# First layer of the preceding unit ahead of the wait for gathered rows, and older layers between the contractions of the last unit

## The chip, the cores and the metric

The kernel runs on one core of one Trainium2 chip. The metric is the device time of one execution in microseconds (us), as a median of several runs; lower is better.

## The reference, cut to what matters

```python
e = stack([tbl_0[ids[:, 0]], ..., tbl_15[ids[:, 15]]], axis=1)      # (2048, 16 tables, 16)
A  = repeat(r_x0, 16, axis=1)                                       # r_x0 is (2048, 39, 16)
Bm = repeat(e, 39, axis=2).reshape(2048, 16 * 39, 16)
z  = einsum('bnh,bnd,nk,khd,kd->bkh', A, Bm, alpha, w, hv)          # (2048, 16, 16)
h  = concatenate([z.reshape(2048, 256), dense_ctx], axis=1)         # (2048, 272)
h  = maximum(h @ W_top1 + b_top1, 0)                                # 512 wide
h  = maximum(h @ W_top2 + b_top2, 0)                                # 256 wide
y  = h @ W_top3                                                     # (2048, 1)
```

All of it is float32. Ten of the sixteen tables are gathered row by row from memory; the six small ones are looked up with one-hot matmuls in a prologue.

## The kernel before, in words

The batch of 2048 rows is cut into eight steps of 256. The last step is cut again into two halves of 128, so the main part has nine units: units 0 to 6 are 256 columns wide, units 7 and 8 are 128 wide. Unit 8 is called `LAST` in the code. In the narrow units a matmul has 128 columns and a DVE product 1024 elements a partition, half of what the others have.

Each engine has a program of its own, written out by hand in order, and the engines meet only at semaphores. For one unit u:

- POOL (GpSimd) issues one indirect DMA for each gathered table and each 128 rows, 160 in all, in order of the batch, into `e_nat` (L304). Unit u waits for all gathers of its step; in the last 128 rows the ten gathers are split into three groups with a semaphore each.
- PE turns the gathered rows (`transpose_e`, L553; in unit 8 three pieces, `transpose_last`, L562). ACT copies the result from a scratch bank into `e_t` (L386, L387; L390 in unit 8).
- PE spreads `e_t` and the looked-up small tables over 128 partitions in three passes (`spread_e(u, c)` for c = 0, 1, 2, all L583).
- DVE multiplies the spread values with the x operand: five products a unit, two for c = 0, two for c = 1, one for c = 2 (L487). They go into four buffers in turn.
- PE contracts each product with the folded weights (`contract(k, u)` for k = 0 to 4, L596) into one bank, which ACT copies to `z` (L371) once all five are in.
- The three dense layers of a unit run during the unit that follows: `first_layer(0)` and `first_layer(1)` (two halves of W_top1, L609, L610, L612), `second_layer` (L622), `third_layer` (L631). ACT empties each from its scratch bank (L393, L394; L397, L398; L404).
- In units 0 to 4 PE also turns the x operand of three units ahead (`transpose_x`, L511, L513). ACT copies it to `x_t`; SP's queue stores it to memory and loads it back, broadcast over partitions, as three loads of 1 MB each (`load_x`, L248).

Four scratch banks go round in the order of a list, `USES`, which `uses_of(u)` builds. PE fills the banks and ACT empties them in that same order, so the order of the calls on PE and the order in `uses_of` belong together. `first_layer` of unit u-1 waits for `z` of unit u-1. `transpose_e(u)` waits for the gathers, and everything behind it on PE waits with it.

Of the kernel before, what the change touches and what calls it, by code (L numbers as in the profile page):

```python
# [91 lines left out]
LAST = len(UNITS) - 1  # L92
# [4 lines left out]
assert set(E_WINDOWS[0][:4]) == set(LAST_GATHERS[0]) and all(c > 0 for c in meets([10, 11, 12, 7, 8])) and meets([14]) == [2]  # L97


def uses_of(u):  # L100
    layers = [(name, u - 1) for name in ("a0", "a1", "b")] if u > 0 else []
    y = [("y", u - 1)] if u > 0 else []
    if u < LAST:
        x = [(name, u + X_AHEAD) for name in XPARTS] if u + X_AHEAD < STEPS else []
        return [("eT", u)] + layers + x + y
    if u == LAST:
        return [("e0", u)] + layers + [("e1", u)] + y + [("e2", u)]
    return layers + y

PRO_USES = [(name, s) for s in range(X_AHEAD) for name in XPARTS]
USES = PRO_USES + [use for u in range(LAST + 2) for use in uses_of(u)]


def interaction_tower(nc, T, out):
    with ExitStack() as ctx:
        def sb(name, shape, dt=F32):
            return ctx.enter_context(nc.sbuf_tensor(name, shape, dt))
# [63 lines left out]
        y = sb("y", [1, 2, W])  # L183
# [137 lines left out]
        def _(act):  # L321
# [101 lines left out]
            for u in range(LAST + 2):  # L423
                if u > 0:
                    copy_z(u - 1)
                for name, of in uses_of(u):
                    empty(name, of)
# [63 lines left out]
        def _(pe):  # L491
            def fill(name, s):
                k, before = scratch(name, s)
                if before > 0:
                    pe.wait_ge(sc_free[k], before)
                return sc[k], sc_full[k]

            def emptied(name, s):
                k, before = scratch(name, s)
                pe.wait_ge(sc_free[k], before + 1)  # L500
# [46 lines left out]
            def transpose_e(u):  # L547
                s, at, wd = UNITS[u]
                pe.wait_ge(gathered[s], 16 * len(GATHERED) * (wd // P))
                dst, full = fill("eT", u)  # L550
                for w in range(2):
                    for j in range(wd // P):
                        ins = nc.tensor.transpose(dst[0:E_ROWS[w], w * W + j * P:w * W + (j + 1) * P],  # L553
                                                  e_nat[:, SUB * s + j, E_COL0[w]:E_COL0[w] + E_ROWS[w]], ident)
                ins.then_inc(full, 1)

            def transpose_last(c):
                for landed in range(c + 1):
                    pe.wait_ge(gathered_last[landed], 16 * len(LAST_GATHERS[landed]))
                dst, full = fill(f"e{c}", LAST)  # L560
                col0 = E_COL0[E_WINDOW_OF[c]]
                nc.tensor.transpose(dst[0:LAST_ROWS[c], 0:P], e_nat[:, STEPS * SUB - 1, col0:col0 + LAST_ROWS[c]], ident).then_inc(full, 1)  # L562

            def spread_e(u, c):
                s, at, wd = UNITS[u]
                if u > 0:

                    pe.wait_ge(prod_ready, NPIECE * (u - 1) + min(2 * (c + 1), NPIECE))
                if u == LAST:
                    emptied(f"e{c}", u)  # L570
                    rows, window = LAST_ROWS[c], c
                else:
                    if c == 0:
                        pe.wait_ge(et_ready, u + 1)
                    if c == 1:
                        emptied("eT", u)
                    rows, window = E_ROWS[E_WINDOW_OF[c]], E_WINDOW_OF[c]
                for l in range(2 if c < 2 else 1):
                    terms = [(sel_e2[0:rows, c, l, :] if c < 2 else sel_e[0:rows, c, :], e_t[0:rows, window, 0:wd])]
                    terms += [(sel_o2[:, n, l, :] if c < 2 else sel_o[:, n, :], oh_t[:, a, s * W + at:s * W + at + wd])  # L580
                              for n, (cc, a) in enumerate(OH_TERMS) if cc == c]
                    for n, (sel, e) in enumerate(terms):
                        ins = nc.tensor.matmul(e_rep[c][:, l * W:l * W + wd], sel, e, start=n == 0, stop=n == len(terms) - 1)  # L583
                ins.then_inc(e_full, 1)

            def contract(k, u):
                wd = UNITS[u][2]
                if k == 0 and u > 0:
                    pe.wait_ge(z_ready, u)
                n = NPIECE * u + k  # L590
                pe.wait_ge(prod_ready, n + 1)
                for half in range(2):
                    for q in range(4):

                        pair = 4 * half + q
                        ins = nc.tensor.matmul(zp[32 * q:32 * q + 32, half * W:half * W + wd], c_all[:, k, pair, :],  # L596
                                               piece[n % NPR][:, pair * wd:(pair + 1) * wd],
                                               start=k == 0 and half == 0, stop=k == NPIECE - 1 and half == 1)
                ins.then_inc(contracted, 1)

            def first_layer(g, u):
                s, at, wd = UNITS[u]
                dst, full = fill(f"a{g}", u)
                pe.wait_ge(z_ready, u + 1)
                b = slice(s * W + at, s * W + at + wd)
                for mm in range(2):
                    part, cols = slice(mm * W, mm * W + wd), slice((2 * g + mm) * P, (2 * g + mm + 1) * P)
                    w_at = B + (2 * g + mm) * P
                    nc.tensor.matmul(dst[:, part], dense_parts[:, w_at:w_at + P], dense_parts[:, b], start=True, stop=False)  # L609
                    nc.tensor.matmul(dst[:, part], dense_parts[LOW, N1 + w_at:N1 + w_at + P], dense_parts[LOW, b], start=False, stop=False)  # L610
                    for a in range(2):
                        ins = nc.tensor.matmul(dst[:, part], w1[:, a, cols], z[:, a, 0:wd], start=False, stop=a == 1)  # L612
                ins.then_inc(full, 1)

            def second_layer(u):
                wd = UNITS[u][2]
                dst, full = fill("b", u)
                for m in range(2):
                    for c in range(N1 // P):
                        if m == 0 and c % 2 == 0:  # L620
                            emptied(f"a{c // 2}", u)
                        ins = nc.tensor.matmul(dst[:, m * W:m * W + wd], w2[:, c, m * P:(m + 1) * P], h1[:, c, 0:wd],  # L622
                                               start=c == 0, stop=c == N1 // P - 1)
                ins.then_inc(full, 1)

            def third_layer(u):
                wd = UNITS[u][2]
                dst, full = fill("y", u)
                emptied("b", u)
                for c in range(N2 // P):  # L630
                    ins = nc.tensor.matmul(dst[0:1, 0:wd], w3[:, c:c + 1], h2[:, c, 0:wd], start=c == 0, stop=c == N2 // P - 1)  # L631
                ins.then_inc(full, 1)
# [29 lines left out]
            for u in range(LAST):  # L662
                if u == 1:
                    pe.wait_ge(mlp_in, 32)
                    pe.wait_ge(dense_ready, 3)
                transpose_e(u)
                if u > 0:
                    first_layer(0, u - 1)
                for c in range(3):
                    spread_e(u, c)  # L670
                if u > 0:
                    first_layer(1, u - 1)
                contract(0, u)
                contract(1, u)
                if u > 0:
                    second_layer(u - 1)
                if u + X_AHEAD < STEPS:
                    transpose_x(u + X_AHEAD)
                contract(2, u)
                contract(3, u)  # L680
                if u > 0:
                    third_layer(u - 1)
                contract(4, u)
            transpose_last(0)
            first_layer(0, LAST - 1)
            spread_e(LAST, 0)
            first_layer(1, LAST - 1)
            contract(0, LAST)
            contract(1, LAST)
            second_layer(LAST - 1)  # L690
            transpose_last(1)
            spread_e(LAST, 1)
            third_layer(LAST - 1)
            contract(2, LAST)
            contract(3, LAST)
            transpose_last(2)
            spread_e(LAST, 2)
            contract(4, LAST)
            first_layer(0, LAST)
            first_layer(1, LAST)  # L700
# [93 lines left out]
```

## Time and profile before

| | us |
|---|---|
| median of 3 runs | 255.01 |
| lowest and highest of these | 253.54, 256.29 |
| the profiled execution, its own time | 257.47 |
| its span from first to last instruction | 255.6 |

The profiled execution spends 1.87 us outside its span. The mean granted clock of TensorE over the span is 0.927 of full speed; the two levels are 2.4 GHz (1.00) and 1.2 GHz (0.50). PE is the TensorE's matmuls, PEld its weight loads, DVE VectorE, ACT ScalarE, POOL GpSimd, SP SyncE. Times in rows are us from the start of the span unless marked ns.

### The profile page before, as it was taken

Reading aid. Unit: us, or ns where it says so; the run is one execution under the profiler, and the core shown is the slowest. Engines: PE = TensorE matmul, PEld = TensorE weight load, DVE = VectorE, ACT = ScalarE, POOL = GpSimd, SP = SyncE. Lnnn points to the kernel's source line nnn. Section 1 sums busy time; section 2 is a strip of 40 time slices with the busy share of each in tenths; the row PEclk is TensorE's granted clock in tenths of the full one; section 3 lists DMA queues with packets and bytes.
Section 4 is the critical chain, followed back from the end, with each engine's and each line's share of the span. In section 5 each row is a group of like instructions: output and inputs, shape, how many; then the busy total and the mean of one; then the engine's idle time right before and its main releaser. Section 6 shows DMA issues by size and latency. Waiting matters only on the chain. (4 is left out here: it accounts for less than half of the span.)

```text
span 255.6 us, 4240 instructions
## 1 busy us (share of the span) xinstructions
PE 215.9 (84%) x1786; PEld 145.3 (57%) x1786; DVE 138.2 (54%) x116; ACT 65.2 (26%) x149; POOL 159.2 (62%) x164
## 2 busy tenths in 40 slices
PE   0469999995869999999992999999449999998495
PEld 0347577753537666676671567576236657765274
DVE  2379999994963931950960079069103945312400
ACT  2502736624021133133131122312211131222111
POOL 4877778878777777777777777777777770000000
PEclk9958999998999999999999599999957999999957
DMA  5999999959379649929939900898920000000000
GB/s 179 266 362 367 425 327 269 395 222 252 91 195 389 133 113 354 247 60 316 290 65 352 252 9 9 226 324 242 295 36 9 7 7 4 0 3 0 3 0 0
DMA packets 20740, 45.34 MB, mean 177 GB/s; under 512 B 5770, under 2 KB 14195, under 8 KB 17395
## 3 DMA queue, kind: packets, MB, share of 16 engines
q1 hardware_dynamic: 15584, 43.76, 53.1%
q0 software_dynamic: 5120, 1.32, 4.3%
q8 instruction: 14, 0.23, 0.4%
q14 instruction: 4, 0.02, 0.0%
q10 hardware_dynamic: 18, 0.01, 0.0%
HBM read 39.80 MB, written 5.28 MB: 176 GB/s over the span
## 5 line engine op out<-in xcount | busy, mean ns | idle before, releaser
L304 POOL DMA_INDIRECT e_nat<-in_tbl_dram,ids x160 | 159.0, 994 | 51.4 <-issue 48.5
L487 DVE TENSOR_TENSOR prod<-x_odd,bank 128x2048 f32<-128x2048 f32 (+1 forms) x25 | 44.9, 1855 | 46.8 <-issue 37.7
L487 DVE TENSOR_TENSOR prod<-x_even,bank 128x2048 f32<-128x2048 f32 x20 | 44.3, 2281 | 45.4 <-issue 42.0
L596 PE MATMUL bank<-prod,c_all 128*32 128x256 f32 (+1 forms) x720 | 43.7, 359 | 5.7 <-DVE prod L487 5.7
L612 PE MATMUL bank<-z,late 128*128 128x256 f32 (+1 forms) x144 | 42.9, 428 | 0.0
L524 PE MATMUL bank<-late,small_parts 125*64 125x512 bf16 x216 | 33.1, 407 | 5.8 <-DVE late L466 5.4
L466 DVE TENSOR_SCALAR late<-x_odd,const 125x2048 bf16<-125x2048 f16 x54 | 36.3, 744 | 2.7 <-DMA x_odd<-idx 2.0
L596 PEld LDWEIGHTS bank<-prod,c_all 128*32 128x32 f32 x720 | 21.2, 109 | 22.1 <-DVE prod L487 9.3
L622 PE MATMUL bank<-h,late 128*128 128x256 f32 (+1 forms) x144 | 31.9, 379 | 0.0
L612 PEld LDWEIGHTS bank<-z,late 128*128 128x128 f32 x144 | 26.7, 219 | 6.5 <-issue 0.9
L524 PEld LDWEIGHTS bank<-late,small_parts 125*64 125x64 bf16 x216 | 19.6, 116 | 17.6 <-issue 7.2
L622 PEld LDWEIGHTS bank<-h,late 128*128 128x128 f32 x144 | 26.2, 206 | 5.6 <-issue 2.9
L393 ACT ACTIVATE h<-bank,vectors 128x256 f32<-128x256 f32 (+1 forms) x18 | 8.1, 452 | 64.2 <-PE bank L612 64.2
L583 PE MATMUL bank<-e_t,sel_e 80*128 80x256 f32 (+4 forms) x72 | 21.1, 384 | 1.3 <-ACT e_t L390 0.9
L553 PE MATMUL bank<-const,e_nat 128*80 128x128 f32 (+1 forms) x30 | 5.7, 318 | 14.0 <-DMA e_nat<-in_tbl_dram,ids 11.8
L383 ACT ACTIVATE x_t<-bank 128x512 f32<-128x512 f32 (+1 forms) x24 | 11.2, 530 | 22.3 <-PE bank L511 22.3
L511 PE MATMUL bank<-const,x_nat 128*128 128x128 f32 x64 | 10.1, 305 | 6.8 <-DMA const<-in_const_dram 6.8
L583 PEld LDWEIGHTS bank<-e_t,sel_e 112*128 112x128 f32 (+2 forms) x72 | 12.3, 205 | 3.9 <-issue 1.4
L583 PE MATMUL bank<-oh_t,sel_o 128*128 128x256 bf16 (+1 forms) x63 | 14.1, 272 | 0.0
L511 PEld LDWEIGHTS bank<-const,x_nat 128*128 128x128 f32 x64 | 9.1, 208 | 8.2 <-DMA const<-in_const_dram 6.8
L397 ACT ACTIVATE h<-bank,vectors 128x256 f32<-128x256 f32 (+1 forms) x9 | 4.1, 451 | 37.7 <-PE bank L622 37.7
L553 PEld LDWEIGHTS bank<-const,e_nat 128*80 128x80 f32 (+1 forms) x30 | 3.4, 142 | 17.5 <-DMA e_nat<-in_tbl_dram,ids 13.2
(49 smaller groups left out, 138.4 us busy)
## 6 DMA issues: line engine op xcount, KB each, us to landing
x_even<-x_by_f SPq DMA_DIRECT2D x12, 1024.0 KB, 10.1
x_odd<-x_by_f SPq DMA_DIRECT2D x12, 1024.0 KB, 8.2
x_by_f<-x_t SPq DMA_DIRECT2D x8, 640.0 KB
x_nat<-in_r_x_dram SPq DMA_DIRECT2D x8, 624.0 KB, 6.9
x_odd<-idx SPq DMA_DIRECT2D x6, 512.0 KB, 6.9
e_nat<-in_tbl_dram,ids POOLq DMA_INDIRECT x160, 3.8
prod<-n_dense_and_weights_dram SPq DMA_DIRECT2D x1, 1536.0 KB, 17.0
prod<-in_sel_a_dram SPq DMA_DIRECT2D x1, 1280.0 KB, 11.6
```

What stands on the lines that cost most here:

```text
L304: nc.gpsimd.indirect_dma_start(e_nat[:, g, n * D:(n + 1) * D], None, T[f"tbl_{t}"], bass.IndirectOffsetOnAxis(ap=ids[:, g, t:t + 1], axis= ...
L383: nc.scalar.activation(dst, src[:, 0:W * dst.shape[1]].rearrange("p (b n) -> p b n", n=W), ACT.Copy).then_inc(free, 1)
L393: nc.scalar.activation(h1[:, m, 0:wd], src[:, 0:wd], ACT.Relu, bias=b1[:, m:m + 1])
L466: nc.vector.tensor_scalar(onehot[n % NOH][0:VP, :], idx[DENSE.index(t)][0:VP, :], vocab_row[0:VP, row:row + 1], None, ALU.is_equal).then_i ...
L487: nc.vector.tensor_tensor(piece[n % NPR][:, 0:HALF_H * wd].rearrange("p (h n) -> p h n", n=wd), x, e, ALU.mult).then_inc(prod_ready, 1)
L511: ins = nc.tensor.transpose(dst[:, a * W + j * P:a * W + (j + 1) * P], x_by_h[:, j, a, :], ident)
L524: ins = nc.tensor.matmul(bank[g][64 * side:64 * side + 64, :], parts, onehot[n % NOH][0:VP, g * 512:(g + 1) * 512], start=c == 0, stop=c = ...
L553: ins = nc.tensor.transpose(dst[0:E_ROWS[w], w * W + j * P:w * W + (j + 1) * P], e_nat[:, SUB * s + j, E_COL0[w]:E_COL0[w] + E_ROWS[w]], i ...
L583: ins = nc.tensor.matmul(e_rep[c][:, l * W:l * W + wd], sel, e, start=n == 0, stop=n == len(terms) - 1)
L596: ins = nc.tensor.matmul(zp[32 * q:32 * q + 32, half * W:half * W + wd], c_all[:, k, pair, :], piece[n % NPR][:, pair * wd:(pair + 1) * wd ...
L612: ins = nc.tensor.matmul(dst[:, part], w1[:, a, cols], z[:, a, 0:wd], start=False, stop=a == 1)
L622: ins = nc.tensor.matmul(dst[:, m * W:m * W + wd], w2[:, c, m * P:(m + 1) * P], h1[:, c, 0:wd], start=c == 0, stop=c == N1 // P - 1)
```

## The change

In units 4, 5 and 6 both halves of the preceding unit's first layer are called ahead of `transpose_e`, which holds the wait for the gathers. In the other units the order stays: transposes, first half, the three spreads, second half.

In unit 8 the three turns, the three spreads, the contractions and the layers of unit 7 are put in another order. No instruction is added or taken away; `uses_of` follows the new order, so ACT empties in it and the scratch banks are dealt out anew.

```diff
+FIRST_LAYER_FIRST = (4, 5, 6)
 def uses_of(u):
...
     if u < LAST:
         x = [(name, u + X_AHEAD) for name in XPARTS] if u + X_AHEAD < STEPS else []
+        if u in FIRST_LAYER_FIRST:
+            return layers[:2] + [("eT", u)] + layers[2:] + x + y
         return [("eT", u)] + layers + x + y
     if u == LAST:
-        return [("e0", u)] + layers + [("e1", u)] + y + [("e2", u)]
+        a0, a1, b = layers
+        return [("e0", u), a0, ("e1", u), a1, b, ("e2", u)] + y
...
+                if u in FIRST_LAYER_FIRST:
+                    first_layer(0, u - 1)
+                    first_layer(1, u - 1)
                 transpose_e(u)
-                if u > 0:
+                if u > 0 and u not in FIRST_LAYER_FIRST:
                     first_layer(0, u - 1)
                 for c in range(3):
                     spread_e(u, c)
-                if u > 0:
+                if u > 0 and u not in FIRST_LAYER_FIRST:
                     first_layer(1, u - 1)
                 contract(0, u)
                 contract(1, u)
...
             transpose_last(0)
             first_layer(0, LAST - 1)
             spread_e(LAST, 0)
+            transpose_last(1)
             first_layer(1, LAST - 1)
+            spread_e(LAST, 1)
             contract(0, LAST)
+            second_layer(LAST - 1)
             contract(1, LAST)
-            second_layer(LAST - 1)
-            transpose_last(1)
-            spread_e(LAST, 1)
+            transpose_last(2)
+            contract(2, LAST)
+            spread_e(LAST, 2)
             third_layer(LAST - 1)
-            contract(2, LAST)
             contract(3, LAST)
-            transpose_last(2)
-            spread_e(LAST, 2)
             contract(4, LAST)
             first_layer(0, LAST)
             first_layer(1, LAST)
```

## Rows read from the trace of the kernel before

**Rows 1.** The page's line of the granted clock, 40 slices of the span, in tenths

```profile
PEclk9958999998999999999999599999957999999957
```

**Rows 2.** PE's timeline, units 3 to 6: start, length, work, idle before and releaser

```profile
116.76 0.27 PE L609 MATMUL bank<-dense_parts 128*128 128x256 bf16 x1 [0.26 <-ACT z L371]
...
119.52 0.60 PE L583 MATMUL bank<-e_t,sel_e 80*128 80x256 f32 x2
...
122.46 0.27 PE L609 MATMUL bank<-dense_parts 128*128 128x256 bf16 x1
...
134.80 1.21 PE L596 MATMUL bank<-prod,c_all 128*32 128x256 f32 x13
141.17 1.07 PE L553 MATMUL bank<-const,e_nat 128*80 128x128 f32 x4 [5.16 <-DMA e_nat<-in_tbl_dram,ids]
...
154.61 3.72 PE L622 MATMUL bank<-h,late 128*128 128x256 f32 x16
...
163.38 0.63 PE L553 MATMUL bank<-const,e_nat 128*80 128x128 f32 x4
...
180.77 1.21 PE L596 MATMUL bank<-prod,c_all 128*32 128x256 f32 x13
188.62 1.07 PE L553 MATMUL bank<-const,e_nat 128*80 128x128 f32 x4 [6.63 <-DMA e_nat<-in_tbl_dram,ids]
```

**Rows 3.** Stretches: length, busy PE, PEld, DVE, ACT, POOL, clock, DMA share, GB/s

```profile
184.00:184.50 0.50, 0.00 (x0) 0.00 (x0) 0.00 (x0) 0.00 (x0) 0.50 (x1) 0.82 0.93 229
...
242.00:242.50 0.50, 0.15 (x8) 0.00 (x0) 0.00 (x0) 0.29 (x1) 0.00 (x0) 0.85 0.00 0
```

**Rows 4.** POOL's timeline: the last gathers of units 4 and 6

```profile
134.93 0.95 POOL L304 DMA_INDIRECT e_nat<-in_tbl_dram,ids  x1 [0.31 <-issue]
...
184.94 0.94 POOL L304 DMA_INDIRECT e_nat<-in_tbl_dram,ids  x1 [0.30 <-issue]
```

**Rows 5.** Issue to landing of the gathers, first 134.5 to 136, then 160 to 190

```profile
DMA to landing us min/median/max: 6.2/6.2/6.2
```
```profile
DMA to landing us min/median/max: 2.1/2.2/2.6
```

**Rows 6.** Timelines of PE (unit 0's first spread) and of DVE (unit 3)

```profile
60.86 0.70 PE L583 MATMUL bank<-e_t,sel_e 80*128 80x256 f32 x2 [0.47 <-ACT e_t L386]
...
121.08 11.08 DVE L487 TENSOR_TENSOR prod<-x_odd,bank 128x2048 f32<-128x2048 f32 x5 [9.00 <-issue]
```

**Rows 7.** The page's group of ACT's first-layer copies: busy, mean ns, idle before, releaser

```profile
L393 ACT ACTIVATE h<-bank,vectors 128x256 f32<-128x256 f32 (+1 forms) x18 | 8.1, 452 | 64.2 <-PE bank L612 64.2
```

**Rows 8.** PE's timeline: second layer in unit 6, then the start of unit 7

```profile
202.23 3.72 PE L622 MATMUL bank<-h,late 128*128 128x256 f32 x16
...
209.45 0.41 PE L553 MATMUL bank<-const,e_nat 128*80 128x128 f32 x2
```

**Rows 9.** Timeline of unit 8 and of the layers behind it, all engines

```profile
224.83 0.30 PE L562 MATMUL bank<-const,e_nat 128*64 128x128 f32 x1
...
225.69 0.22 PE L609 MATMUL bank<-dense_parts 128*128 128x128 bf16 x1 [0.56 <-ACT z L371]
...
227.49 0.48 PE L583 MATMUL bank<-e_t,sel_e 64*128 64x128 f32 x2
...
228.92 2.35 DVE L487 TENSOR_TENSOR prod<-x_odd,bank 128x1024 f32<-128x1024 f32 x2 [9.09 <-PE bank L583]
...
231.90 2.05 PE L622 MATMUL bank<-h,late 128*128 128x128 f32 x16
...
234.93 0.46 PE L583 MATMUL bank<-e_t,sel_e 112*128 112x128 f32 x2 [0.87 <-ACT e_t L390]
...
235.87 2.35 DVE L487 TENSOR_TENSOR prod<-x_odd,bank 128x1024 f32<-128x1024 f32 x2 [4.60 <-issue]
...
241.50 0.64 PE L596 MATMUL bank<-prod,c_all 128*32 128x128 f32 x16 [1.37 <-DVE prod L487]
...
242.74 0.26 PE L609 MATMUL bank<-dense_parts 128*128 128x128 bf16 x1 [0.59 <-ACT z L371]
...
248.58 3.85 PE L622 MATMUL bank<-h,late 128*128 128x128 f32 x16
```

## The prediction

> **What bounds the kernel now.** I read the page first, then PE's timeline, because PE is busy for most of the span and any long pause on it must be an order or a supply that could be better. The page's line of the granted clock [rows 1] shows four dips below 9; the three late ones are the places that the change touches. PE's timeline [rows 2] shows the first two: ahead of `transpose_e` in units 4 and 6 PE is idle for 5.16 and 6.63 us, and both waits end with a gather. Unit 5 starts at 163.38 without a wait. The gathers come at a fixed pace: the last ones of units 4 and 6 are issued at 134.93 and 184.94, 40 issues apart, so 1.25 us each [rows 4]. No edit touches that pace, and unit 6 can't turn its rows before about 188.6. **So what counts of units 4 to 6 is how long after 188.62 unit 6 ends**; anything won in units 4 and 5 only makes PE wait longer, as long as PE arrives in time.
>
> The third place is unit 8. DVE makes two products at 228.92, two at 235.87, and PE waits 1.37 us for the fifth, at 241.50 [rows 9]. Between them DVE is idle because the second spread stands behind `second_layer`, and the third behind two contractions. Behind that, the granted clock falls at 242.0 to 242.5 [rows 3], after a stretch in which PE stood still before nearly every contraction, and the last layers run at 1.2 GHz.
>
> **Unit 6.** In a full-speed unit a half of the first layer takes 119.52 - 116.76 = 2.76 us, the spreads 122.46 - 119.52 = 2.94, and DVE starts 121.08 - 119.52 = 1.56 after the first spread [rows 2, 6]. After the change both halves (5.5 us) stand in the time in which PE waits, and nothing of them is left behind the transposes. From 188.62: transposes 0.63 at full speed (unit 5's row), 0.47 until ACT has copied `e_t` (unit 0's first spread) [rows 2, 6], so the spread starts at 189.72, DVE at 191.28, and DVE's five products of 11.08 / 5 = 2.22 us each are done at 202.36. PE now waits for DVE in the first two contractions: the second starts at 195.7 and ends at 196.7 (a contraction is some 0.97, half of 1.93 for a pair). From the second layer to the next unit's transposes it takes 209.45 - 202.23 = 7.22 [rows 8], which gives 203.9; the last product (202.36) is in by then. Unit 7 begins at 203.9 in place of 209.45: **5.5 us won**. About 2.8 of it is the second half of the first layer, now paid during the wait; the rest is the first half and the cold clock behind the wait, less PE's new waits for DVE.
>
> **Does PE arrive in time?** This is the price of the reorder: in a unit whose gathers are not late, DVE starts later and PE stands still for it. Unit 3's contractions end at 136.01; 0.8 for `z`, 5.5 for the layers: 142.3, past the gathers' landing (141.17), so unit 4 waits for nothing. ACT now has two copies of the second half, 0.45 each [rows 7], ahead of `e_t` in its queue, where PE has nothing else: transposes to spread become 1.5. DVE starts at 145.4, the second contraction ends at 150.8, and the rest, with the x transposes, takes 163.38 - 154.61 = 8.77: unit 4 ends at 159.6 instead of 163.4. Unit 5 by the same steps: layers done at 165.9, its last gather (issued at 159.94 by the pace) in at 162.1 to 166.1 by the two landing times of [rows 5], DVE at 169.1, second contraction done at 174.5, end at 181.7, against 180.77 + 1.21 = 181.98 before. So unit 5 gives back all that unit 4 won. Unit 6's layers end at 181.7 + 0.8 + 5.5 = 188.0, 0.6 us ahead of the gathers. The cover is thin: each microsecond more on PE in units 4 or 5 would cost 0.4 to 1 at the end.
>
> **Moved x loads.** PE turns the x operand of step 7 in unit 4 some 4 us earlier, so SP stores it and loads step 6's x earlier too; SP's queue issues nothing for the gathers. Step 7's last load waits for unit 5's products, 0.5 us later than before. Loads and gathers share the DMA engines: unit 4's gathers, issued under a load, took 6.2 us to land, others 2.2 [rows 5]; unit 6's last took 188.62 - 184.94 = 3.7. With the load 0.5 later that landing moves by 0 to 0.5; I take 0.3, which leaves **5.2**. The Trainium skill (DMA: Bandwidth & Descriptors, Queues, rings and completion order) says that a DMA engine goes round its queues and switches after each packet, so a gather should wait for a packet and not for a load. By that the 0.3 would be nothing and the gain 5.5; the 6.2 against 2.2 here speaks for a longer wait.
>
> **Unit 8.** Count from its first transposes (T = 224.83 before, 219.6 after, as unit 7 is unchanged). Up to DVE's first pair nothing changes: T + 4.1 [rows 9]. Then, at durations of the same rows: one transpose 0.2; half a layer 1.8 (227.49 - 225.69), to T + 5.8; the second spread, whose `e_t` is copied during that half, with DVE 0.94 after its start: DVE's second pair runs from T + 6.7 to 9.1, against T + 11.0 before. PE: first contraction to T + 7.2, `second_layer` 2.0 to 9.2, second contraction to 9.8, transpose to 10.0, third contraction to 10.6. ACT's copy of the last `e_t` stands behind those of `second_layer`, which end at about T + 9.9, so it is done by 10.3 and hidden. Third spread at 10.6, last product from 11.5 to 12.6, with `third_layer` and the fourth contraction under it. The fifth contraction starts at T + 12.6 in place of 241.50 - 224.83 = 16.67: **4.1 us won**. The wait in `transpose_last(1)` and `(2)` costs nothing: POOL's last gather is 20 issues behind 184.94, at 209.9, long landed. The banks are dealt anew, but each is emptied a layer or more before it is filled again.
>
> **The clock behind it.** PE now pauses for some 0.3 us ahead of the fifth contraction and 0.6 for `z`, where before it also stood still for 0.87 and 1.37 [rows 9], so I expect 2.4 GHz in the tail. Nearest rows: both halves of the first layer took 248.58 - 242.74 = 5.84 at 1.2 GHz, and at full speed 1.8 each: 2.2 us. `second_layer` took 3.85 against 2.05, but would wait some 0.3 for ACT's copy: 1.5 us. **3.7 us**, with nothing as the other bound. The Trainium skill (TensorE: Matmul & The Clock Gate, Part 1) says that "the ramp penalty is <1% of a typical kernel span". By that all cold stretches together would cost less than 2.6 us here, and this term at most that; the rows of the two layers measure 3.7 for one stretch alone, and decide.
>
> **Sum.** 5.2 + 4.1 + 3.7 = 13.0. The profiled execution would take 257.47 - 13.0 = 244.5, span 242.6. It lies 2.46 above the median, which I take as a constant offset: 255.01 - 13.0 = 242.0.
>
> **Rivals.**
> - The tail stays at 1.2 GHz: PE still pauses for DVE and `z`, and the clock fell in unit 6's wait as well (at 184.0, [rows 3]) after only 2 us of standing still. For it: the fall at 242 came after pauses of no more than 1.4. Against: most of these go. 242.0 + 3.7 = 245.7. Chance 0.14.
> - The earlier x loads hold the gathers up: unit 6's last one lands 6.2 after its issue, at 191.1, 2.5 later; or the clock falls in what is left of the wait and in PE's new waits for DVE, which at double duration for the spread's 2.94 costs about the same. For it: unit 4's 6.2. Against: the load in question starts 4 us ahead of that gather, not 1.4. 244.5. Chance 0.16.
> - The gathers aren't late without a profiler (the runs are up to 3.9 us shorter than the profiled one). Then the reorder only delays DVE: unit 5 above takes 21.3 from end to end (160.4 to 181.7) against 18.6, so some 3 us lost in each of units 4 to 6, 9 in all, against 4.1 + 3.7 in the tail: 256 or more. It decides if gathers land 6.6 us earlier in unit 6, a pace of 1.20. Against: half of the 2.46 would be the most I grant to the pace. Chance 0.03.
> - The change fills waits that are refilled at once, so that only unit 8's 4.1 shows: 251. Rows 2 leave no engine that could do that. Chance 0.03.
>
> **How the numbers follow.** The forecast holds 0.64. Its own spread is 1.5 either way, from the offset of the profile (a faster pace would leave PE, not the gathers, as unit 6's bound) and from the 0.5 us steps of unit 8. Reaching down to a forecast with every hidden term at its best, 239, and up to both of the first two rivals in part, 247, leaves out less than 2 in 10. All cases but the third rival lie more than 1% (2.5 us, about what a measurement of this kernel can tell from no change) below 255: faster 0.94, same 0.03, slower 0.03.
>
> **What would show it.** Right: no idle PE ahead of unit 4's transposes; under 2 us, at full clock, ahead of unit 6's, which still start at 188 to 189.5; unit 7's transposes at about 204; DVE's pairs in unit 8 with under 1 us between them and the last contraction 12.6 behind its first transpose; the clock at 1.00 in the tail, half a first layer in 1.8. Wrong: a long gather wait in unit 5 or 6, a half-speed stretch behind 188, or PE reaching unit 6's transposes after 190.

## The result

The changed kernel takes 246.7 us, median of six runs (244.8 to 249.12), against 256.09 for the kernel before (six runs, 253.54 to 261.41). The ratio is 0.9655, 95% interval 0.9569 to 0.9741: 8.8 us less, where 13.0 were forecast; the plain medians differ by 9.4. The ratio, here and below, leaves out runs more than 1.5% above the fastest of their kernel, which for the kernel before are many, so it can differ from the ratio of the medians by more than its interval.

The profiled execution of the changed kernel took 244.8 us with a span of 243.0, 12.6 less than the span before; 242.6 was forecast. The two traces agree with the forecast, the medians don't, and most of the study is about that.

The page's line of the granted clock shows no dip in the late part, where [rows 1] had three:

```profile
PEclk9968999999799999999999999999999999999999
```

PE's timeline of units 4 to 6 after the change (start, length, work, idle before and its releaser), with one row of PE's weight loads (PEld), answers to [rows 2, 8]:

```profile
143.09 0.60 PE L560 MATMUL bank<-const,e_nat 128*80 128x128 f32 x4
...
148.62 1.07 PE L603 MATMUL bank<-prod,c_all 128*32 128x256 f32 x16 [0.89 <-DVE prod L494]
150.72 1.07 PE L603 MATMUL bank<-prod,c_all 128*32 128x256 f32 x16 [1.04 <-DVE prod L494]
...
166.90 0.60 PE L560 MATMUL bank<-const,e_nat 128*80 128x128 f32 x4
...
181.61 1.21 PE L603 MATMUL bank<-prod,c_all 128*32 128x256 f32 x13
183.65 0.27 PE L616 MATMUL bank<-dense_parts 128*128 128x256 bf16 x1 [0.83 <-ACT z L378]
...
189.44 0.63 PE L560 MATMUL bank<-const,e_nat 128*80 128x128 f32 x4
189.44 0.39 PEld L560 LDWEIGHTS bank<-const,e_nat 128*80 128x80 f32 x4 [0.51 <-DMA e_nat<-in_tbl_dram,ids]
...
205.04 0.42 PE L560 MATMUL bank<-const,e_nat 128*80 128x128 f32 x2
```

The long waits for gathers are gone: the transposes at 143.09 and 166.90 have none, and ahead of those at 189.44 only the weight load waits, 0.51 us, which holds PE up by some 0.3 us (the step from the last matmul of the layers to the transposes is 1.24 us here, 0.96 and 0.97 in units 4 and 5). New are PE's pauses for DVE, 0.89 and 1.04 us ahead of the first two contractions of each of the three units. Unit 7 begins at 205.04 in place of 209.45: 4.4 us, not 5.2. Unit 8 and the last layers, all engines, against [rows 9]:

```profile
220.41 0.30 PE L569 MATMUL bank<-const,e_nat 128*64 128x128 f32 x1
...
224.50 4.78 DVE L494 TENSOR_TENSOR prod<-x_odd,bank 128x1024 f32<-128x1024 f32 x4 [9.09 <-PE bank L590]
...
231.35 1.22 DVE L494 TENSOR_TENSOR prod<-x_odd,bank 128x1024 f32<-128x1024 f32 x1 [2.07 <-issue]
...
232.63 0.65 PE L603 MATMUL bank<-prod,c_all 128*32 128x128 f32 x16 [0.41 <-DVE prod L494]
...
233.87 0.22 PE L616 MATMUL bank<-dense_parts 128*128 128x128 bf16 x1 [0.59 <-ACT z L378]
...
237.28 0.61 PE L629 MATMUL bank<-h,late 128*128 128x128 f32 x4
...
241.21 0.27 ACT L411 ACTIVATE y<-bank 1x128 f32<-1x128 f32 x1 [0.78 <-PE bank L638]
```

DVE's first four products now run as one group. The last contraction starts 232.63 - 220.41 = 12.2 us behind the first transposes (16.67 before, 12.6 forecast), and both halves of the last first layer take 237.28 - 233.87 = 3.4 us (5.84 before): 2.4 GHz.

### The profile page after: what moved, and what is told of

It reads as the page before. It is cut to its first block, busy times and chain, and to the rows that moved or that the text cites. A ratio compares the mean times of both kernels' runs of the same rounds, so it can differ in the third digit from the quotient of the medians.

```text
span 243.0 us, 4240 instructions
## 1 busy us (share of the span) xinstructions
PE 207.5 (85%) x1786; PEld 138.3 (57%) x1786; DVE 138.1 (57%) x116; ACT 65.0 (27%) x149; POOL 158.3 (65%) x164
## 4 chain that ended last, share of the span: by engine, by line
PE 40%; issue 18%; DVE 8%; ACT 2%; ACTq 0%
PE bank L629 11%; PE bank L619 9%; PE bank L603 9%; DVE prod L494 8%; PE bank L590 5%; PE bank L617 2%; PE bank L638 2%; ACT z L378 1%; PE bank L616 1%; PE bank L518 1%; PE bank L520 0%; ACT y L411 0%; ACTq L413 0%; ACT h L405 0%; ACT h L400 0%
## 5 line engine op out<-in xcount | busy, mean ns | idle before, releaser
L603 PE MATMUL bank<-prod,c_all 128*32 128x256 f32 (+1 forms) x720 | 44.5, 360 | 9.4 <-DVE prod L494 9.4
L619 PE MATMUL bank<-z,late 128*128 128x256 f32 (+1 forms) x144 | 37.4, 382 | 0.0
L629 PE MATMUL bank<-h,late 128*128 128x256 f32 (+1 forms) x144 | 30.3, 363 | 0.3 <-ACT h L401 0.3
L531 PEld LDWEIGHTS bank<-late,small_parts 125*64 125x64 bf16 x216 | 18.8, 115 | 18.4 <-issue 7.3
L629 PEld LDWEIGHTS bank<-h,late 128*128 128x128 f32 x144 | 24.5, 190 | 5.8 <-issue 2.9
L619 PEld LDWEIGHTS bank<-z,late 128*128 128x128 f32 x144 | 23.2, 189 | 5.3
L590 PEld LDWEIGHTS bank<-e_t,sel_e 112*128 112x128 f32 (+2 forms) x72 | 11.8, 200 | 5.3 <-issue 3.2
L616 PE MATMUL bank<-dense_parts 128*128 128x256 bf16 (+1 forms) x36 | 9.3, 260 | 5.1 <-ACT z L378 5.1
L617 PE MATMUL bank<-dense_parts 32*128 32x256 bf16 (+1 forms) x36 | 9.6, 266 | 0.0
## 6 DMA issues: line engine op xcount, KB each, us to landing
x_even<-x_by_f SPq DMA_DIRECT2D x12, 1024.0 KB, 12.4
```

The lines of the kernel that those rows point to most:

```text
L531: ins = nc.tensor.matmul(bank[g][64 * side:64 * side + 64, :], parts, onehot[n % NOH][0:VP, g * 512:(g + 1) * 512], start=c == 0, stop=c = ...
```

## The experiments

The experiments ran in four rounds on three chips, each beside new runs of the kernel before; each ratio is to those. Two theories at first. A: the profiled execution of before was a usual one, and the forecast's three terms (5.2 for units 4 to 6, 4.1 for the order of unit 8, 3.7 for the tail's clock) hold. B: executions differ, and the terms are worth less in others.

**The kernel before again** (no edit).

> The kernel before, unchanged. Theory A (the profiled execution of before was a usual one, and its distance of 2.5 us to the median is an offset of the profile): a second trace shows the same three stretches at 1.2 GHz in the late part (units 4, 6 and the last layers), span about 253 to 256. Theory B (executions differ in where the clock falls and how late the gathers land, and the first trace was an unlucky one): the second trace lacks one of the stretches, above all the one in the last layers, and the times of the rounds spread by 3 us or more. Ratio to before 1.00 under both.

258.23 us median of 12 runs, ratio 1.0046 (0.9986 to 1.0105). PE's timeline of this second trace:

```profile
141.14 0.75 PE L553 MATMUL bank<-const,e_nat 128*80 128x128 f32 x4 [4.63 <-DMA e_nat<-in_tbl_dram,ids]
...
163.97 0.63 PE L553 MATMUL bank<-const,e_nat 128*80 128x128 f32 x4
...
188.84 1.07 PE L553 MATMUL bank<-const,e_nat 128*80 128x128 f32 x4 [6.26 <-DMA e_nat<-in_tbl_dram,ids]
...
208.69 0.42 PE L553 MATMUL bank<-const,e_nat 128*80 128x128 f32 x2
```

The waits are within 0.6 us of those in [rows 2], and the three late half-speed stretches are there again (141 to 149, 186 to 193, 240 to 251). So the first trace was not an unlucky one. The runs nevertheless spread from 253.2 to 260.9. Both theories have a part: the places are the same each time, their cost is not. And 255.01, the median that the forecast started from, came from three runs; the 69 runs of the kernel before beside the experiments have a median of 256.9.

**Units 4 to 6 alone**: the functions of the change, with unit 8's calls and `uses_of(LAST)` as before.

> Only units 4 to 6 changed, unit 8 in the old order. Theory A: 5.2 us less than before, ratio 0.980; the tail's half-speed stretch stays. Theory B: the wait and the cold clock of unit 6 vary between executions, so less than 5.2 on the median, 1 to 4 us, ratio 0.984 to 0.996.

253.76 us, ratio 0.9959 (0.9911 to 1.0007): 1.0 us by the ratio, 3.7 by the medians, both within theory B's 1 to 4 us. Its trace has unit 7 at 204.75, as in the full change, so 4.7 us had been won by then (3.9 against the second trace of before). Its tail ran at half speed from 232.9 to 246.5, against some 10 us in the first trace of before, but little was lost by that: from unit 7's start to the copy of `y` it takes 249.38 - 204.75 = 44.6 us, against 253.88 - 209.45 = 44.4. The profiled execution, 252.97 us, is 4.5 and 3.6 below the two of before.

**Unit 8 alone**:

```diff
-FIRST_LAYER_FIRST = (4, 5, 6)
+FIRST_LAYER_FIRST = ()
```

> Only unit 8 changed, units 4 to 6 in the old order. Theory A: 4.1 for the order and 3.7 for the clock, 7.8 us less, ratio 0.969. Theory B with the tail's clock as the lottery: 4.1 to 6 us less, ratio 0.976 to 0.984, and traces of before without the cold tail exist.

251.09 us, ratio 0.9699 (0.9596 to 0.9803): 7.7 us, as theory A had it, but three of the eight runs make this ratio, and the medians differ by 6.4. The terms of unit 8 show better in its trace: the last contraction starts 239.00 - 226.79 = 12.2 us behind the first transposes, and the copy of `y` 247.58 - 239.00 = 8.6 behind that, both as in the full change; the 8.6 stands in all eleven traces with the new order of unit 8. The trace also shows something that the two of before do not: unit 5's transposes wait 4.10 us for a gather, unit 6's begin at 191.81, and unit 7 at 211.41.

**The changed kernel again** (no edit).

> The changed kernel again, beside its parts. Theory A: 13 us less, ratio 0.949, the sum of the two parts. Theory B: 9 to 10 us less as measured first, ratio 0.962, and PE again waits for no gather, so its own spread comes from PE and DVE alone.

244.89 us, ratio 0.9643 (0.9560 to 0.9727). The first ratio is confirmed. By the medians it is 12.6 us less: theory B's forecast by the ratio, theory A's by the medians. Against unit 8 alone, units 4 to 6 add 0.9643 / 0.9699, or 1.5 us, by the ratios, a difference within the two intervals, and 251.09 - 244.89 = 6.2 by the medians. The 5.2 is the term that the runs leave open. In the trace unit 7 begins at 205.09, and the transposes of units 5 and 6 wait again, 0.35 and 0.39 us:

```profile
166.93 0.63 PE L560 MATMUL bank<-const,e_nat 128*80 128x128 f32 x4 [0.35 <-DMA e_nat<-in_tbl_dram,ids]
...
189.50 0.63 PE L560 MATMUL bank<-const,e_nat 128*80 128x128 f32 x4 [0.39 <-DMA e_nat<-in_tbl_dram,ids]
```

**The tail's clock**, in the kernel before, by matmuls that do nothing else:

```diff
+            def fill_clock(n):
+                for _ in range(n):
+                    nc.tensor.matmul(e_rep[0][:, 0:W], dense_parts[:, B:B + P], dense_parts[:, 0:W], start=True, stop=True)
...
             third_layer(LAST - 1)
+            fill_clock(8)
             contract(2, LAST)
+            fill_clock(6)
             contract(3, LAST)
             transpose_last(2)
             spread_e(LAST, 2)
+            fill_clock(11)
             contract(4, LAST)
```

> The kernel before with 25 extra matmuls (128 columns of weights, 256 moving columns, bf16, some 0.11 us each, results not used) in PE's pauses of unit 8, ahead of contractions 2, 3 and 4. The order of the work stays. If the tail's clock is what the forecast said: the last layers run at 2.4 GHz, half of the first layer 1.8 us, about 3.7 us less than before less what the fillers delay (up to 0.5): ratio 0.986 to 0.988. If the tail's cold stretch is not caused by the pauses: no change, ratio 1.00.

254.84 us, ratio 0.9901 (0.9864 to 0.9939): 2.5 us, about 1 short of the expectation. PE's timeline of the trace:

```profile
139.44 0.63 PE L553 MATMUL bank<-const,e_nat 128*80 128x128 f32 x4 [2.73 <-DMA e_nat<-in_tbl_dram,ids]
...
167.14 1.08 PE L553 MATMUL bank<-const,e_nat 128*80 128x128 f32 x4 [7.98 <-DMA e_nat<-in_tbl_dram,ids]
...
188.91 0.64 PE L553 MATMUL bank<-const,e_nat 128*80 128x128 f32 x4 [1.31 <-DMA e_nat<-in_tbl_dram,ids]
...
240.59 0.22 PE L609 MATMUL bank<-dense_parts 128*128 128x128 bf16 x1 [0.59 <-ACT z L371]
...
244.00 0.61 PE L622 MATMUL bank<-h,late 128*128 128x128 f32 x4
```

The last first layer takes 244.00 - 240.59 = 3.4 us: the pauses in unit 8 did cause the cold tail, and filling them is enough to cure it. The surprise is unit 5. In this execution unit 4 got its rows early (139.44), and unit 5 then waited 7.98 us. SP's queue and POOL's timeline, same trace:

```profile
156.67 2.21 SPq L248 DMA_DIRECT2D x_even<-x_by_f  x3
```
```profile
159.52 0.94 POOL L304 DMA_INDIRECT e_nat<-in_tbl_dram,ids  x1 [0.30 <-issue]
```

159.52 is the last gather of step 5. It lands at 167.1, 7.6 us after its issue; the x loads of step 6 had gone out 2.9 us before it. In the first trace these loads started at 160.95, behind that gather (issued at 159.95, by the pace of [rows 4]), and unit 5 waited for nothing. The loads start when unit 4 has turned its x operand, so **a faster unit 4 sends them into unit 5's last gathers**; that they are the cause is tested further down.

**The gather waits filled**, in the kernel before: `fill_clock(40 if u == 4 else 56)` ahead of `transpose_e(u)` in units 4 and 6.

> The kernel before with extra matmuls of the same kind in the gather waits of unit 4 (40) and unit 6 (56), order unchanged. It takes the cold clock out of units 4 and 6 and leaves the order: if 5.2 us of units 4 to 6 are half clock and half order, the first spread of unit 6 starts 3.5 us behind its transposes in place of 5.9, and the time falls by 2.4. If the order is all, no change. If the fillers run past the gathers' landing, up to 1 us slower in that execution.

259.22 us, ratio 1.0115 (1.0065 to 1.0166): 1.2% longer. PE's timeline:

```profile
135.14 4.54 PE L636 MATMUL bank<-dense_parts 128*128 128x256 bf16 x40
...
141.11 0.63 PE L553 MATMUL bank<-const,e_nat 128*80 128x128 f32 x4 [1.43 <-DMA e_nat<-in_tbl_dram,ids]
...
167.78 1.07 PE L553 MATMUL bank<-const,e_nat 128*80 128x128 f32 x4 [6.94 <-DMA e_nat<-in_tbl_dram,ids]
...
187.67 6.29 PE L636 MATMUL bank<-dense_parts 128*128 128x256 bf16 x56
193.79 0.60 PE L553 MATMUL bank<-const,e_nat 128*80 128x128 f32 x4
```

As a test of the clock's share in unit 6 it failed: unit 4 ran at full speed, so the x loads went out at 158.34 instead of 160.95, unit 5 waited 6.94 us, PE came to unit 6 late, and the 56 fillers ran past the gathers. This trace does show that half of the change's idea alone (a warm unit 4) is taken back in unit 5. In the changed kernel the loads also go out early (158.06), and unit 5's transposes at 166.90 are about when those gathers land; the 5.5 us of layers ahead of them hide it.

**One half of the layer ahead** in units 4 to 6, the other behind the spreads:

```diff
         if u in FIRST_LAYER_FIRST:
-            return layers[:2] + [("eT", u)] + layers[2:] + x + y
+            return layers[:1] + [("eT", u)] + layers[1:] + x + y
...
                 if u in FIRST_LAYER_FIRST:
                     first_layer(0, u - 1)
-                    first_layer(1, u - 1)
...
-                if u > 0 and u not in FIRST_LAYER_FIRST:
+                if u > 0:
                     first_layer(1, u - 1)
```

> The changed kernel, but only the first half of the layer ahead of the transposes in units 4 to 6, the second half behind the spreads as before. If PE, not the gathers, sets units 4 to 6 of the changed kernel, this is cheaper where the gathers are not late: PE's waits for DVE in the first two contractions (0.89 and 1.04 us) go, so PE arrives earlier in unit 6, and then waits for gathers; unit 7 begins at about 204.6 in place of 205.0: same time within 1 us as the changed kernel. If the second half ahead of the wait is what counts (forecast: 2.8 of the 5.5), unit 7 begins at 206.5 or later, 1.5 us slower than the changed kernel.

246.69 us, ratio 0.9587 (0.9541 to 0.9632). PE has no pauses for DVE, but comes to unit 5 early, waits 5.38 us for gathers that land at 167.2, and unit 7 begins at 207.13. The trace is at the second expectation's place, 2 us behind the change at unit 7, but the ratio doesn't tell the two kernels apart.

**One half ahead in units 4 and 5, both in unit 6** (`HALVES_AHEAD = {4: 1, 5: 1, 6: 2}` in place of the tuple).

> The changed kernel with one half ahead in units 4 and 5, both in unit 6. Both theories: PE reaches unit 6's transposes before the gathers (at 184 to 188.3, landing at about 188.6), unit 7 begins at about 204.0: 1 us less than the changed kernel. If the waits that come back in units 4 and 6 let the clock fall, no better or up to 2 us worse.

248.32 us, ratio 0.9636 (0.9589 to 0.9684): the 1 us did not come. The trace is of the longest of its runs, 252.69 us. In it unit 5 waits 5.21 us, and the clock falls there (165 to 180) and again in unit 6, right behind its two pauses for DVE (203.4 to 206.7).

Two suspicions were left: the x loads (theory C: they hold the gathers up; D: they don't) and the clock in the new pauses (E; F: the slower executions of the changed kernel have another cause). For C, three waits on SP:

```diff
             for s in range(2, STEPS):
                 sp.wait_ge(x_t_out[s % 2], 16 * (s // 2 + 1))
+                if s >= 5:
+                    sp.wait_ge(gathered[s - 1], 16 * len(GATHERED) * SUB)
```

**Loads held, in the kernel before.**

> The kernel before, with SP holding the x loads of steps 5, 6 and 7 until the gathers of steps 4, 5 and 6 have landed (three waits on SP, nothing else). Theory C (the x loads hold the gathers up: unit 5's last one lands 2 us after its issue when the load starts after it, 7 us when it starts before): gathers land 2 to 2.5 us after their issue, unit 4 turns its rows at about 137.5 in place of 141, unit 5 at 163 to 164 in every execution, unit 6 at 187.2; 1.5 to 2 us less on the median, and the times spread less. Theory D (the landing is slow for another reason, the loads only happen to be there): landings stay at 4 to 7 us, time unchanged or worse, because the loads come later. DVE must not wait for x in units 5 to 7, else it is slower for that.

255.06 us, ratio 0.9984 (0.9955 to 1.0012). POOL, PE and SP in the trace:

```profile
160.25 0.95 POOL L306 DMA_INDIRECT e_nat<-in_tbl_dram,ids  x1 [0.31 <-issue]
...
162.66 1.07 PE L555 MATMUL bank<-const,e_nat 128*80 128x128 f32 x4 [4.72 <-DMA e_nat<-in_tbl_dram,ids]
162.66 1.17 SPq L248 DMA_DIRECT2D x_even<-x_by_f  x2
```

The last gather lands 2.4 us after its issue instead of 7.6: C is shown, D has fallen. The Trainium skill (DMA: Bandwidth & Descriptors, Queues, rings and completion order) says that a DMA engine goes round its queues and switches after each packet. From that I had read that a gather waits for a packet of the other queue and not for a load; 7.6 against 2.4 us does not bear this reading out. The median doesn't fall: unit 6, which counts, turns its rows at 187.74, about 1 us earlier, and the clock falls in the waits all the same. What falls is the spread: the twelve runs take 253.4 to 255.83 us, the seventeen of the kernel before beside them 253.8 to 260.66.

**Loads held, in the changed kernel.**

> The changed kernel with the same three waits on SP. PE set its units 4 to 6 and waited for gathers 0.4 us at most. Theory C: gathers land earlier than PE comes, so nothing moves: within 0.7 us of the changed kernel, unit 7 at 204.5 to 205. Theory D: the same.

245.49 us, ratio 0.9534 (0.9473 to 0.9596). Three runs took 242.9 to 243.8 at mean clocks of 0.986 to 1.0, three 247.2 to 247.8, all at 0.965: two groups, told apart by the clock. The ratio is that of the first group; the medians differ by 9.9. The trace, of a run of 243.54, has no wait for a gather in units 4 to 6, unit 6 at 187.92 and unit 7 at 203.77. No trace of the second group was taken.

**Loads held, halves 1, 1, 2.**

> One half of the layer ahead in units 4 and 5, both in unit 6, with the same three waits on SP. Theory C: unit 5's 5.2 us wait of the run without the held loads falls to under 1, unit 6's gathers are in at 187.2, PE comes at 184.7 to 187, unit 7 begins at about 202.6: 2.4 us less than the changed kernel, 242.5. Theory D: unit 5 waits as before, time as without the held loads, 248.

244.06 us, ratio 0.9552 (0.9510 to 0.9593). Unit 5's wait is down to 1.19, unit 6 turns its rows at 187.13, close to what C says; unit 7 begins at 204.3, not 202.6. Why, PE's timeline and the stretches (length, busy PE, PEld, DVE, ACT, POOL, granted clock, DMA share, GB/s) show:

```profile
192.40 1.07 PE L604 MATMUL bank<-prod,c_all 128*32 128x256 f32 x16 [0.89 <-DVE prod L495]
194.51 1.93 PE L604 MATMUL bank<-prod,c_all 128*32 128x256 f32 x16 [1.04 <-DVE prod L495]
196.37 4.43 PE L630 MATMUL bank<-h,late 128*128 128x256 f32 x16
```
```profile
193.00:194.00 1.00, 0.47 (x11) 0.00 (x0) 1.00 (x1) 0.00 (x0) 0.69 (x2) 1.00 0.95 385
194.00:195.00 1.00, 0.49 (x8) 0.27 (x12) 1.00 (x2) 0.00 (x0) 0.70 (x2) 0.71 1.29 385
195.00:196.00 1.00, 1.00 (x16) 0.33 (x8) 1.00 (x1) 0.00 (x0) 0.71 (x1) 0.50 1.01 206
...
197.00:198.00 1.00, 1.00 (x4) 0.82 (x3) 1.00 (x1) 0.00 (x0) 0.74 (x1) 0.58 1.13 231
```

Behind the pauses of 0.89 and 1.04 us the clock goes to 1.2 GHz for some 3 us: the contraction at 194.51 takes 1.93 in place of 1.07, the second layer 4.43 in place of 3.72.

**Loads held, one half ahead in all three.**

> One half ahead in units 4 to 6, with the same three waits on SP. Theory C: unit 5's wait of 5.4 falls under 1, unit 6 turns its rows at 187.2, unit 7 begins 16 us later at 203.3: 1.7 us less than the changed kernel. Theory D: as without the held loads, 246.7.

245.49 us, ratio 0.9625 (0.9587 to 0.9664). Unit 5's wait fell to 1.54, unit 6 turned its rows at 186.99 after 5.19 us of idle time, cold, and unit 7 began at 205.33, not 203.3: with less to do ahead of the wait the clock falls in it, as in the kernel before.

For E, the fillers (`fill_pause`, the matmul of `fill_clock`) go into a scratch bank that `second_layer` overwrites:

```diff
...
+                if u in FIRST_LAYER_FIRST:
+                    fill_pause(u, 7)
                 contract(0, u)
+                if u in FIRST_LAYER_FIRST:
+                    fill_pause(u, 8)
                 contract(1, u)
```

**Pauses filled, in the changed kernel.**

> The changed kernel with 7 and 8 extra matmuls (0.11 us each, results overwritten) in PE's pauses ahead of the first and second contraction of units 4 to 6, where it waits for DVE. Theory E (the changed kernel's executions of 247 to 249 are those in which the clock falls in these new pauses): that group goes, all executions 244 to 246, mean granted clock 0.975 or more in each. Theory F (they come from gathers or loads, or from the tail): the group stays, clock 0.965 in it.

245.8 us, ratio 0.9558 (0.9501 to 0.9616). All runs have a mean clock of 0.979 or 0.993; without the fillers it went down to 0.965. They take 244.27 to 247.23, where the twelve runs of the changed kernel reach 249.12. The top of the spread is gone, but not the spread, and this trace has a gather wait of 1.49 us in unit 6. Two of the longest runs without fillers (248.2 and 249.12) had 0.979 as well, so the clock in these pauses is not all of it.

**Pauses filled and loads held.**

> The same fillers with the x loads held until the gathers have landed. Without the fillers three executions took 243 to 244 and three 247 to 248. Theory E: all six at 243 to 244. Theory F: two groups again.

244.36 us, ratio 0.9501 (0.9451 to 0.9551), all six runs between 244.03 and 244.79. The group at 247 to 248 is not there, as E has it. That E is the cause is not shown: the runs with the loads held and no fillers are six, of another round and chip. The fillers may cost something themselves, since the faster group had 243 to 244 without them.

**Halves 1, 1, 2 with both.**

> One half ahead in units 4 and 5, both in unit 6, loads held, and the fillers in unit 6 alone, where the trace without them shows half speed from 194.7 to 197.6, right behind the two pauses. Theory E: that stretch goes and the median falls from 244.1 by up to 1.5 us, to 242.5 to 243.5; the fastest version. Theory F: 244 as before.

244.9 us, ratio 0.9501 (0.9445 to 0.9557): no gain on the median. In the profiled execution PE came to unit 6 earlier and the clock fell in the gather wait itself (from 186.9 to 193.7), ahead of the fillers. The expected 1.5 us missed.

**Units 4 to 6 with the filled tail.**

> Units 4 to 6 changed, unit 8 in the old order with the fillers of the run with the filled tail. It shows what the change of units 4 to 6 is worth when the tail's clock can't fall in either kernel: by the forecast 5.2 less than the filled tail alone (254.8), 249.6. If units 4 to 6 gain only what their own run showed: 1 to 3.7 less, 251 to 253.8.

250.7 us, ratio 0.9767 (0.9706 to 0.9828). Against the filled tail alone that is 0.9767 / 0.9901, or 3.5 us, and 3.6 by the medians, across two rounds: between the two expectations by the ratio, and what units 4 to 6 alone had by the medians.

## Why the prediction was right and wrong

Of 242.0 forecast and 246.7 measured, 4.7 us apart, 2.46 are the offset that the forecast subtracted, 0.3 the sum (the profiled execution took 244.8 in place of 244.5), and 1.9 the distance of the changed kernel's median from its profiled execution.

**What bounds the kernel**: right. The three places were the ones, in both traces of before, and the spans of the two profiled executions differ by 12.6. One reading was off: the line in [rows 1] has five dips below 9, not four; the fifth is early and plays no part.

**Unit 8's order and the tail's clock**: right in mechanism and size. 4.1 was 4.4 in the trace; the last layers' 3.7 was 3.8, from the last contraction to the copy of `y`, 241.21 - 232.63 = 8.6 against 253.88 - 241.50 = 12.4, by this row of the kernel before:

```profile
253.88 0.27 ACT L404 ACTIVATE y<-bank 1x128 f32<-1x128 f32 x1 [0.78 <-PE bank L631]
```

Together 7.8 were forecast; unit 8 alone measured 7.7 by the ratio and 6.4 by the medians. Rival 1 did not happen in any trace with the new order. The sentence that the prediction quoted from the Trainium skill (TensorE: Matmul & The Clock Gate, Part 1), "the ramp penalty is <1% of a typical kernel span", is said there of a kernel's first matmuls, so the prediction read too much into it when it put all cold stretches under it. Here one stretch of several was worth about 1% alone, 2.5 us net of the fillers' own cost.

**Unit 6, "5.5 us won", then 5.2**: right in mechanism; by the start of unit 7 the trace had 4.4. Of the 0.8 missing, 0.74 were there before the change acts: unit 3's last contraction stood at 135.54 in this execution, and at 134.80 in [rows 2]. Counted from it, unit 7 began after 69.50 us in place of 74.65, so 5.15 were won; against the second trace of before (208.69 - 135.30 = 73.39) it is 3.9. The same 0.74 and 0.4 us more on PE made PE ready for unit 6 at about 189.2, not at 188.0, and the gathers let it begin at 189.44. In the runs the term stays open: 1.0 by the ratio and 3.7 by the medians for units 4 to 6 alone, 1.5 and 6.2 on top of unit 8, 3.5 and 3.6 with the filled tail, 5.1 and 6.0 on top of unit 8 with the loads held and the pauses filled.

**Moved x loads, 0.3 us**: too small, and in part rival 2. The three loads of step 7, before and after:

```profile
173.16 7.08 SPq L248 DMA_DIRECT2D x_odd<-x_by_f  x3
174.55 7.08 SPq L255 DMA_DIRECT2D x_odd<-x_by_f  x3
```

The last of the three ends each row, so it went out 1.4 us later, not 0.5. Unit 6's last gather, issued at 185.09, let the transposes begin 4.35 us later, against 3.7 before; in the second trace of the change it is 189.50 - 184.66 = 4.8, with the pauses filled 190.36 - 184.41 = 6.0, and with the loads held 187.13 - 184.76 = 2.4 (halves 1, 1, 2). From unit 3's last contraction to unit 7 the changed kernel took 69.5, 70.0 and, with the pauses filled, 71.0 us in its traces, and 69.5 in both traces with the loads held: the loads cost it 0 to 1.5 us, by execution. In unit 5, where I had 6.2 us as the upper bound, a gather lands after as much as 7.6; there the layers ahead of the transposes hide nearly all of it.

**The clock in PE's new waits for DVE**: the second half of rival 2, to which I gave a joint 0.16. The sum gave these pauses no clock cost. The clock does fall behind them in two traces, both of halves 1, 1, 2; in the two traces of the change and the one with the loads held it stays at 1.00 behind the same pauses. That they make the changed kernel's runs of 247 to 249 us fits their mean clocks and the runs with fillers, and is not shown.

**"It lies 2.46 above the median, which I take as a constant offset"**: the step that failed most. The profiled execution of the changed kernel lay 1.9 below its median of six, and at its median in the repeat (244.86 and 244.89). 257.47 is an ordinary time for the kernel before, near the median of its 69 later runs (256.9); 255.01 was a low median of three. From 257.47 the sum gives 244.5, from the median of three 242.0; the changed kernel's two medians are 246.7 and 244.89.

**The other rivals**: the third (gathers not late without a profiler) would have cost time, 256 us or more; the runs fell by 9 to 13, and all traces of before wait for gathers in units 4 and 6. The fourth (only unit 8's 4.1 shows, 251) lies above every run of the change.

The lowest ratio here, 0.9501, is that of the changed kernel with the loads held and the pauses filled, and of halves 1, 1, 2 with both. The interval of the first, 0.9451 to 0.9551, lies below both of the change's own (from 0.9560), but its median of 244.36 is close to the better of the change's two (244.89), and halves 1, 1, 2 with the loads held has 244.06. Which version is fastest is not settled.

## What to carry to other kernels

A wait that is filled with moved work is only half of the account: what that work covered in its old place (here PE's pauses while DVE makes its first products) comes back as idle time, and short pauses can cost a clock level (some 1.6 us in the trace of halves 1, 1, 2 with the loads held). When a stage gets faster, follow the transfers that its end releases and see whose small, late transfers they will meet. And take the spread of a kernel's runs before the profiled execution is set against a median of three: here that offset was half of the miss, and how the long runs are counted moved the gain of units 4 to 6 from 1.0 to 3.7 us.

## What the runs showed of the hardware

An indirect gather that lands 2.4 us after its issue when the loads are held until it is in took 7.6 us when three 1 MB loads had been issued 2.9 us before it. The granted clock fell to 1.2 GHz while PE still worked, with pauses of about 1 us between its pieces of work: in unit 6 with 0.89 and 1.04 (at 194.5, loads held, halves 1, 1, 2), where it stayed there for some 3 us, and in the tail with 0.46 to 1.37, where it stayed there for 7 to 14. It does not always fall: behind the same 0.89 and 1.04 it stayed at 1.00 in all nine units of three other traces.
